# Typed projections of a graph-attention layer: rows grouped by node type before the products

## The diff under test

A new phase ahead of the experts' part counts the nodes of each type and gives each node a slot, so that the slots fill 28 tiles of 128 rows of which each holds nodes of one type only; the slots that no node takes hold zero rows. During the experts' part GpSimd writes each node's number to its slot in memory (`node_dram`) and the sync queue fills `node_dram` and `xs_dram`. The tables' stage is one block: normalised rows are scattered to `xs_dram` by slot, loaded back a tile at a time, transposed, and multiplied with the weights of the tile's one type, which TensorE's sequencer picks by a register. VectorE copies the product; the eight maps are copied by ScalarE and VectorE in turns. GpSimd scatters q rows and 16 KB table rows to the nodes' places; slots without a node point out of bounds and are dropped. The loop over tiles is unrolled.

```diff
+SORTED = (N + TYPES * (P - 1)) // P
+NOWHERE = 65536
...
@@ phase_experts
+        @block.gpsimd
+        def _(pool):
+            pool.iota(ids[:, :], pattern=[[TP, NT]], base=0, channel_multiplier=1).then_inc(drawn, 1)
+            pool.memset(away[:, :], NOWHERE).then_inc(drawn, 1)
+            pool.memset(nothing[:, :], 0.0).then_inc(drawn, 1)
...
+            for n in range(NT):
+                pool.indirect_dma_start(out=s.node_dram, out_offset=bass.IndirectOffsetOnAxis(ap=s.slot[:, n:n + 1], axis=0), in_=ids[:, n:n + 1],
+                                        in_offset=None).then_inc(named, 16)
...
+        @block.sync
+        def _(sp):
+            sp.wait_ge(drawn, 3)
+            sp.dma_start(s.node_dram.rearrange("(p k) o -> p (k o)", p=P), away[:, :]).then_inc(filled, 16)
+            sp.dma_start(s.xs_dram.rearrange("(p k) n -> p k n", p=P), nothing[:, :].unsqueeze(1).to_broadcast([P, SORTED, D])).then_inc(filled, 16)
...
+def phase_sort(nc, s):
...
+        @block.gpsimd
+        def _(pool):
+            pool.memset(ones[:, :], 1.0).then_inc(made, 1)
+            pool.memset(upto[:, :], 1.0).then_inc(made, 1)
+            pool.wait_ge(made, 2)
+            pool.affine_select(out=upto[:, :], in_=upto[:, :], compare_op=ALU.is_ge, fill=0.0, base=0, pattern=[[1, TP]], channel_multiplier=-1).then_inc(made, 1)
...
+        @block.tensor
+        def _(pe):
+            pe.wait_ge(made, 3)
+            pe.matmul(s.bank[5][0:TP, 0:NT * TYPES], upto[:, :], everyone, start=True, stop=True)
+            pe.matmul(s.bank[6][0:TP, 0:NT * TYPES], ones[:, :], everyone, start=True, stop=True).then_inc(p, 1)
...
+            step(dve.tensor_copy(count[:, :, :], s.bank[6][0:TP, 0:NT * TYPES].rearrange("p (t y) -> p t y", y=TYPES)))
+            for y in range(TYPES):
+                side(dve.tensor_tensor_scan(before[:, :, y], zero_seq[:, :], count[:, :, y], 0.0, ALU.add, ALU.add))
...
+            step(dve.tensor_reduce(place[:, :], count[:, :, :], AX.X, ALU.add))
+            step(dve.tensor_copy(s.slot[:, :], place[:, :]))
...
@@ phase_ffn0
+        phase_sort(nc, s)
         phase_norm_to_T(nc, s, xT, "n1", load)
...
@@ phase_tables
+            sp.dma_start(node[:, :], s.node_dram.rearrange("(k p) o -> p (k o)", p=P), allow_slow_non_contiguous=True).then_inc(w_in, 16)
...
+            sp.wait_ge(sorted_in, 16 * NT)
+            for t in range(SORTED):
+                if t >= 3:
+                    sp.wait_ge(x_turned, t - 2)
+                sp.dma_start(x_rows[:, t % 3, :], s.xs_dram[t * P:(t + 1) * P, :]).then_inc(x_in[t % 3], 16)
+
+        @block.gpsimd
+        def _(pool):
+            for t in range(NT):
+                pool.wait_ge(normed, t + 1)
+                pool.indirect_dma_start(out=s.xs_dram, out_offset=bass.IndirectOffsetOnAxis(ap=s.slot[:, t:t + 1], axis=0), in_=xn[:, t, :],
+                                        in_offset=None).then_inc(sorted_in, 16)
+            pool.wait_ge(w_in, 16 * NW)
+            for t in range(SORTED):
+                pool.wait_ge(out, 2 * t + 1)
+                pool.indirect_dma_start(out=q_dram, out_offset=bass.IndirectOffsetOnAxis(ap=node[:, t:t + 1], axis=0), in_=qkv[:, t % 2, 0:D],
+                                        in_offset=None, bounds_check=N - 1, oob_is_err=False).then_inc(q_sent[t % 2], 16)
+                pool.wait_ge(tab_act, MAPS // 2 * (t + 1))
+                pool.wait_ge(tab_dve, MAPS // 2 * (t + 1))
+                pool.indirect_dma_start(out=kv_rows, out_offset=bass.IndirectOffsetOnAxis(ap=node[:, t:t + 1], axis=0), in_=tab[:, t % 2].rearrange("p r w d -> p (r w d)"),
+                                        in_offset=None, bounds_check=N - 1, oob_is_err=False).then_inc(t_sent[t % 2], 16)
...
         @block.vector
...
+            def take(t):
+                if t >= 2:
+                    dve.wait_ge(q_sent[t % 2], 16 * (t // 2))
+                    dve.wait_ge(turned, t - 1)
+                for part, (lo, hi) in enumerate(PARTS):
+                    dve.wait_ge(mm, 2 * t + part + 1)
+                    dve.tensor_copy(qkv[:, t % 2, lo:hi], qkv_bank(t, part)).then_inc(out, 1)
+
+            def place_maps(t):
+                if t >= 2:
+                    dve.wait_ge(t_sent[t % 2], 16 * (t // 2))
+                for m in range(1, MAPS, 2):
+                    dve.wait_ge(tab_mm, t * MAPS + m + 1)
+                    dve.tensor_copy(tab[:, t % 2, :, m // HEADS, m % HEADS * DK:(m % HEADS + 1) * DK], tab_bank(t, m)[:, :].rearrange("p (r d) -> p r d", r=RELS)).then_inc(tab_dve, 1)
...
         @block.tensor
...
+            def turn_x(t):
+                pe.wait_ge(x_in[t % 3], 16 * (t // 3 + 1))
...
+                for f in range(FH):
+                    i = pe.transpose(x_bank[:, t % 2 * D + f * P:t % 2 * D + (f + 1) * P], x_rows[:, t % 3, f * P:(f + 1) * P], s.ident[:, :])
+                i.then_inc(x_turned, 1)
+
+            def typed(t):
...
+                for part, (lo, hi) in enumerate(PARTS):
+                    for f in range(FH):
+                        i = pe.matmul(qkv_bank(t, part), xT[:, t % 2, f, :], w[:, f, bass.ds(kinds[t % BATCH], 1), lo:hi].rearrange("p o n -> p (o n)"), start=(f == 0), stop=(f == FH - 1))
                     i.then_inc(mm, 1)
...
+            kinds[:] = load_columns(nc, TENSOR, s.kind_of, 0, BATCH, TYPES - 1)
+            typed(0)
+            turn(0)
+            for t in range(SORTED):
+                if t + 2 < SORTED:
+                    turn_x(t + 2)
+                if t + 1 < SORTED:
...
+                    typed(t + 1)
+                tables(t)
+                if t + 1 < SORTED:
+                    turn(t + 1)
```

More of the change, by code:

```diff
@@ L32 @@
 SPRAY = 112
-ACTIVATION, SP = mybir.EngineType.Activation, mybir.EngineType.SP
+ACTIVATION, SP, TENSOR = mybir.EngineType.Activation, mybir.EngineType.SP, mybir.EngineType.PE
 PAD_DST = 3348
@@ L1071, in phase_experts @@
         HB, OB = 4, 4
+        ids, away, nothing = sb("ids", [TP, NT], I32), sb("away", [P, SORTED], I32), sb("nothing", [P, D])
+        filled, drawn, named = (s.sem("f_" + n) for n in ("filled", "drawn", "named"))
+        @block.gpsimd
[3 more added lines that the diff above has]
+            pool.memset(nothing[:, :], 0.0).then_inc(drawn, 1)
+            pool.wait_ge(drawn, 3)
+            pool.wait_ge(filled, 16 * 2)
+            for n in range(NT):
+                pool.indirect_dma_start(out=s.node_dram, out_offset=bass.IndirectOffsetOnAxis(ap=s.slot[:, n:n + 1], axis=0), in_=ids[:, n:n + 1],
+                                        in_offset=None).then_inc(named, 16)
+            pool.wait_ge(named, 16 * NT)
+        @block.sync
[3 more added lines that the diff above has]
+            sp.dma_start(s.xs_dram.rearrange("(p k) n -> p k n", p=P), nothing[:, :].unsqueeze(1).to_broadcast([P, SORTED, D])).then_inc(filled, 16)
         @block.tensor
@@ L1129, in _, with sb, side, step @@
                                              op0=ALU.mult, op1=ALU.add).then_inc(oa, 1)
+def phase_sort(nc, s):
+    with ExitStack() as ctx:
+        def sb(name, shape, dt=F32):
+            return ctx.enter_context(nc.sbuf_tensor("k_" + name, shape, dt))
+        upto, ones = sb("upto", [TP, TP]), sb("ones", [TP, TP])
+        count, before = sb("count", [TP, NT, TYPES]), sb("before", [TP, NT, TYPES])
+        zero_seq, steps, junk = sb("zero_seq", [TP, NT]), sb("steps", [TP, NT + 3]), sb("junk", [TP, NT + 3])
+        tiles, ends, shift = sb("tiles", [TP, TYPES]), sb("ends", [TP, TYPES]), sb("shift", [TP, TYPES])
+        place, kind = sb("place", [TP, NT]), sb("kind", [1, SORTED])
+        made, v, p = s.sem("k_made"), s.sem("k_v"), s.sem("k_p")
+        everyone = s.is_type[:, :, :].rearrange("p t y -> p (t y)")
+        block = ctx.enter_context(nc.Block())
+        @block.gpsimd
[4 more added lines that the diff above has]
+            pool.affine_select(out=upto[:, :], in_=upto[:, :], compare_op=ALU.is_ge, fill=0.0, base=0, pattern=[[1, TP]], channel_multiplier=-1).then_inc(made, 1)
+            pool.iota(steps[:, :], pattern=[[1, NT + 3]], base=0, channel_multiplier=0, allow_small_or_imprecise_dtypes=True).then_inc(made, 1)
+        @block.tensor
[3 more added lines that the diff above has]
+            pe.matmul(s.bank[6][0:TP, 0:NT * TYPES], ones[:, :], everyone, start=True, stop=True).then_inc(p, 1)
+        @block.vector
+        def _(dve):
+            n = [0]
+            def side(ins):
+                n[0] += 1
+                ins.then_inc(v, 1)
+            def step(ins):
+                side(ins)
+                dve.wait_ge(v, n[0])
+            step(dve.memset(zero_seq[:, :], 0.0))
+            dve.wait_ge(p, 1)
+            step(dve.tensor_copy(count[:, :, :], s.bank[6][0:TP, 0:NT * TYPES].rearrange("p (t y) -> p t y", y=TYPES)))
+            for y in range(TYPES):
+                side(dve.tensor_tensor_scan(before[:, :, y], zero_seq[:, :], count[:, :, y], 0.0, ALU.add, ALU.add))
+            dve.wait_ge(v, n[0])
```

(200 more changed lines are left out.)

## The computation

```python
def _typed_matmul(x, W, node_type):
    all_t = jnp.einsum('ni,tio->tno', x, W)
    return all_t[node_type, jnp.arange(x.shape[0])]

# h: the layer-normalised rows
k = _typed_matmul(h, k_linears, node_type).reshape(n, N_HEADS, D_K)
q = _typed_matmul(h, q_linears, node_type).reshape(n, N_HEADS, D_K)
v = _typed_matmul(h, v_linears, node_type).reshape(n, N_HEADS, D_K)
q_att = jnp.einsum('nhd,rhde->rnhe', q, relation_att)
v_msg = jnp.einsum('nhd,rhde->rnhe', v, relation_msg)
aw_q_edge = q_att[etype, col_idx]
msg_edge = v_msg[etype, row_idx]
attn_score = jnp.sum(aw_q_edge * k[row_idx], axis=-1)
```

## Where the time went without the edit

| what | value |
|---|---|
| median of 3 runs | 4649.41 us (4647.22 to 4655.07) |
| the profiled execution, own time / span | 4652.38 us / 4650.6 us |
| PE, DVE, ACT, POOL busy over the span | 86%, 32%, 20%, 20% |
| mean granted clock of TensorE | 0.934 of full |
| tables' stage: first weight load issued | at 2966.74 us |
| first typed matmul (L1298) | at 3009.6 us |
| last table store issued (L1219) | at 3433.2 us |
| first selection of the edges' attention (L1595) | at 3444.91 us |

### One profiled run, no edit

One profiled execution on the slowest core, in us unless ns is written; L12 is line 12 of the kernel. 1 busy time (PEld: TensorE's weight loads), 2 busy tenths in 40 slices (PEclk: granted clock), 3 DMA queues, 4 the chain that ended last, 5 costly groups with the idle time before them and its releaser, 6 DMA issues. The chain is left out here.

```text
span 4650.6 us, 45625 instructions
## 1 busy us (share of the span) xinstructions
PE 3997.5 (86%) x13957; PEld 2390.4 (51%) x13957; DVE 1490.2 (32%) x3449; ACT 900.6 (19%) x2541; POOL 936.9 (20%) x913
## 2 busy tenths in 40 slices
PE   6669989999999999999998899799968888756693
PEld 3434444555555555545554677555536666624362
DVE  6662011011101101110113433422229898746004
ACT  2100011000100000010002233222224444401121
POOL 4777720000000000000000000000026777500203
PEclk8889999999999999999998899799989999967797
DMA  6795233333233323323332000134468888612232
GB/s 238 262 269 165 62 61 101 104 98 98 77 108 99 99 89 99 99 68 101 106 107 71 1 0 0 39 114 131 131 214 266 283 282 283 212 46 84 72 107 77
DMA packets 364043, 572.08 MB, mean 123 GB/s; under 512 B 70226, under 2 KB 315211, under 8 KB 360670
## 3 DMA queue, kind: packets, MB, share of 16 engines
q1 hardware_dynamic: 258578, 401.29, 26.7%
q0 software_dynamic: 53312, 116.35, 8.2%
q10 hardware_dynamic: 52033, 52.89, 3.9%
HBM read 453.59 MB, written 117.04 MB: 123 GB/s over the span
## 5 line engine op out<-in xcount | busy, mean ns | idle before, releaser
L1393 POOL DMA_INDIRECT c_rows<-kv_dram,c_idx x416 | 447.6, 1076 | 2978.1 <-ACT c_idx L1490 2832.5
L783 PE MATMUL bank<-a_ring,hr 128*128 128x448 f32 (+1 forms) x2100 | 815.5, 550 | 80.8 <-DMA a_ring<-a_dram 77.9
L783 PEld LDWEIGHTS bank<-a_ring,hr 128*128 128x128 f32 (+1 forms) x2100 | 403.6, 194 | 486.5 <-issue 471.7
L697 DVE SCALAR_TENSOR_TENSOR g_scratch<-bank,b_hh,g_scratch 128x448 f32<-128x448 f32 x70 | 47.8, 683 | 1601.6 <-PE bank L808 1601.6
L783 PE MATMUL bank<-a_ring,x 128*128 128x448 f32 (+1 forms) x1400 | 533.8, 542 | 2.9 <-ACT x L490 2.9
L421 POOL DMA_INDIRECT a_dram<-wt,addr x416 | 410.8, 987 | 195.5 <-issue 114.4
L783 PEld LDWEIGHTS bank<-a_ring,x 128*128 128x128 f32 (+1 forms) x1400 | 265.0, 190 | 267.4 <-issue 263.5
L808 PE MATMUL bank<-hT,w_hh 128*128 128x448 f32 x840 | 350.6, 540 | 2.9 <-DVE g_scratch L701 2.9
L1617 PE MATMUL bank<-c_sel,c_msg 128*128 128x128 f32 x1664 | 225.0, 291 | 65.1 <-DVE c_msg L1509 63.3
L1298 PE MATMUL bank<-wqkv,x_tile 128*125 128x512 f32 (+1 forms) x800 | 266.7, 492 | 14.0 <-ACT x_tile L1253 11.1
L1617 PEld LDWEIGHTS bank<-c_sel,c_msg 128*128 128x128 f32 x1664 | 205.0, 201 | 88.5 <-issue 54.3
(11 more groups left out here) (333 smaller groups left out, 4548.5 us busy)
## 6 DMA issues: line engine op xcount, KB each, us to landing
a_ring<-a_dram SPq DMA_DIRECT2D x140, 1120.0 KB, 5.3
c_q_win<-q_dram SPq DMA_DIRECT2D x416, 128.0 KB
kv_dram<-tab SPq DMA_DIRECT2D x25, 1792.0 KB
a_dram<-zero_row SPq DMA_DIRECT2D x7, 5600.0 KB, 19.6
a_ring<-a_dram ACTq DMA_DIRECT2D x35, 1120.0 KB, 9.8
said<-kw_dram SPq DMA_DIRECT2D x37, 512.0 KB
x_w<-in_L_ffn_w_dram SPq DMA_DIRECT2D x16, 1024.0 KB
g_scratch<-kw_dram SPq DMA_DIRECT2D x19, 512.0 KB, 7.3
```

Source lines behind the costliest of these rows:

```text
L783: mm = pe.matmul(agg_bank[n % 2][f][:, 0:CH], hr[l % 2][0:m, t, f * P:(f + 1) * P], ring[0:m, (n * KGS + g) % AG, t % KG, :], start=(t == ...
L1393: pool.indirect_dma_start(out=rows[:, u, k, :], out_offset=None, in_=kv_dram, in_offset=bass.IndirectOffsetOnAxis(ap=idx[:, u * 4 + k:u * ...
```

## Expected

The prediction took TensorE to bound the tables' loop. Its sum was 4649 - 152 (loop) + 7 (later first product) + 12 (sort) + 4 (drain) = 4520 us; it gave 4515 us, range 4480 to 4570.

## Measured

The kernel now needs 3.8% less time.

The changed kernel takes 4474.68 us (median of 4 runs, 4469.06 to 4477.32) against 4652.24 us for the kernel before in the same rounds: the ratio is 0.9617, with a 95% interval of 0.9603 to 0.9632, so 178 us less. The forecast was 4515 us with 4480 to 4570 as its range; the time lies 5 us under the low end.

A forecast was written before the change was run, and what follows sets the result against it.

The forecast's parts named there:

- 11.7 us of products down to 2.7: Tables' loop: a tile's typed products on TensorE fall from 11.7 us to a quarter, some 2.7 us.
- the sum for a tile after the change: New tables' loop: TensorE wants 8.5 to 9.5 us a tile, taken as 9.2; 28 tiles 258 us, 152 us less.
- transposes and waits: New tables' loop: transposes, now also of x, add some 1.2 us a tile and small waits as much.
- Emptying the maps with two engines: Tables' loop: a tile's eight maps, 5.2 us before, take 3.7 to 4.5 us with two engines emptying the banks.
- The stores' bound: New tables' loop: 2.1 MB of tables plus 0.26 MB of q and x at 284 GB/s, 8.3 us a tile, close behind TensorE.
- The drain: End of the tables' loop: the last 2 MB scatter drains in about 4 us more.
- The serial additions: Around the tables' loop: first product 7 us later behind the row scatters, sort 12 us, last scatter's drain 4 us.
- The way to the other side: Table scatters of 16 KB rows at half rate, 140 GB/s: 17 us a tile, kernel 4735 us; chance of slower 0.04.

## Afterwards

### Why the direction was right and the time fell under the range

- **The main cause.** Three quarters of the typed products left TensorE, which set the pace of the loop (97.1 of 100 us busy before, 98 to 99 after). With the old kernel multiplying each tile by one type's weights alone, which also leaves out three of VectorE's four masked passes, the kernel took 4466 us, 188 us less; the whole change brought 178 us. VectorE was busy for 27 of 100 us in the old loop, so its part of this was not the bound. A tile fell from 16.34 to 8.30 us on average. That step of the forecast, 11.7 us of products down to 2.7, held: 2.75 were measured.
- **The step that failed: the sum for a tile after the change.** The forecast put it at 9.2 us and the loop's gain at 152 us; the loop gave 184.7 us. 28 tiles at 0.9 us less are 25 us of the 33 us missed. The 9.2 us were 2.7 of products, 3.7 to 4.5 of maps, 1.2 of transposes and as much for small waits. Measured: products 2.7, maps 4.9, transposes with the step to the next tile 0.7, waits near none (2.6 us in 200), so 8.3 us. The maps were set too low and the rest too high. The 2.4 us for transposes and waits had no row behind them: in the kernel before, the time from a tile's transposes to its next products was 1.1 us, waits included.
- **Emptying the maps with two engines brought 0.28 us a tile,** not the 0.7 to 1.5 that the forecast took. With ScalarE alone on the changed kernel a tile took 8.58 us and the kernel 4485 us. The forecast read the maps' 5.2 us as set by ScalarE's 589 ns copies. With two engines the eight maps still take 4.9 us: the weight loads ahead of them wait in turn for both engines' copies (25.1 and 18.1 us in 200 us). That three banks for pairs of matmuls are too few is a likely reason, and no run changed their number.
- **The stores' bound was misjudged.** 2.36 MB a tile at the 284 GB/s of the gathers made 8.3 us, so the forecast saw the stores close behind TensorE. That the new loop also takes 8.3 us is chance: with half of its typed products taken away, a whole tile took 6.97 us where it had taken 8.25, and the DMA engines moved 348 GB/s at 0.85 of their time. Nor does every tile move 2.36 MB: only the 3125 rows with a node, of 28 x 128 = 3584, are written, and the rate in the new loop swung between 102 GB/s (3080 to 3090 us) and 288 (3090 to 3130), with 251 as its mean. The Trainium skill, "DMA: Bandwidth & Descriptors", section "Anatomy of one DMA — SWDGE (gpsimd) path", fits 2.0 us plus the bytes at 436 GB/s: an estimate of 6.8 us for a scatter of 2.10 MB, and the trace's median to landing is 7.0 us.
- **The loop's ends were left out.** The forecast counted 25 tiles of the old loop as 410 us, but from the first product to the last store issued it took 423.6: a whole tile took 16.77 us by TensorE's timeline (the forecast read 16.5; its own division, 340 / 20.5, gives 16.6), and each end holds work beside the steady pace. The new loop has 238.9 us against 28 x 8.30 = 232. That is 14 - 7 = 7 us more of gain. The drain behind it was forecast 4 us longer and was 3.6 us shorter (11.7 to 8.1).
- **The serial additions were sized well.** The first product starts 8.0 us later in its stage (7 forecast): 25 scatters take 37.0 us from first to last, then come landing, load and transposes. The sort took 8.7 us (12 forecast, from no row). With the sort, the node numbers' scatters and the fills alone added to the old kernel it took 4667.26 us against 4654.12, 8 to 18 us more, so the additions by themselves bring no gain elsewhere.
- **The whole sum.** The forecast's terms add up to 4520 us, and 4515 was given without a reason for the 5 us. Against 4475 measured the sum is 45 us too high: 33 by the loop, 8 by the drain and 3 by the sort, less 1 by the first product's start; some 3 us stay unassigned.
- **The way to the other side did not open.** It asked for scatters of 16 KB rows at half the gathers' 284 GB/s; with such scatters as the bulk, 288 GB/s were moved over a stretch of the changed kernel and 348 with half of its typed products left out.
- **What stays open.** In the traces of before and after, the unchanged gated part ended 10.2 us earlier after the change, and 6.6 us earlier with the additions alone; but it also ended 3.8 us earlier in the old kernel with one type's products, which has no new tensor and no change ahead of that place. The gathers of the edges' attention, unchanged too, took 592 us in the kernel before, 597 after the change and 612 with the additions alone. Whether the new tensors in memory move such times, or one execution differs from the next, wasn't separated. The loop (-184.7), its preparation (+8.0), its drain (-3.6) and the sort (+8.7) sum to -171.6 us; the 6 us between them and the 178 measured may be of this kind.

### What to carry to other kernels

Where TensorE computes every alternative and a mask picks one, sorting rows into tiles of one kind pays by the products left out, read from the busy time of the group; here it cost 8.7 us for the sort and 8.0 us of a scatter that must land whole, against 184.7 us. Build the new tile time from the starts of the groups in the timeline, which show what overlaps, and don't add a margin for waits to an engine that shows almost none. A rate of one form of transfer is no bound for another: read the GB/s beside the DMA share of a stretch with that form.

### What the runs showed of the hardware

- With half of the typed products, a loop whose traffic is mostly indirect scatters of 128 rows of 16 KB moved 348 GB/s at a DMA share of 0.85. In the changed kernel it was 244 GB/s at 0.59. Divided by the share, an estimate of the rate if the engines were full, these are 409 and 414 GB/s. The old form of the stores, 112 and 13 rows in two direct transfers, made 244 GB/s at 0.77 in the run with one type's products, which is 317, and the gathers of 2 KB rows 284 at 0.89, which is 319.
- An indirect scatter holds GpSimd for 0.98 us with 128 rows of 16 KB and for 0.99 us with 128 rows of 1 KB, but for 1.19 us with 125 rows of 1 KB: the bytes don't set it. The first two drop rows that are out of bounds and the third has no such check, so the number of rows isn't shown to be the reason.
- Eight maps on half-height tiles took 4.9 us with two engines emptying three banks and 5.3 us with one; a second emptying engine was worth 7% of the group.
